# Attention on one Trainium2 core: the turned weights' high part meets both parts of the values in one matmul

### Which function is being tuned?

```python
def _L0_attn_ref(x, Wq, bq, Wk, bk, Wv, bv, Wo, bo):     # 32 sequences of 36 patches + 128 texts, 256 wide
    q, k, v = (split(x @ Wq.T + bq), split(x @ Wk.T + bk), split(x @ Wv.T + bv))   # 16 heads of 16
    scores = jnp.einsum('bhqd,bhkd->bhqk', q, k) / jnp.sqrt(jnp.float32(HEAD_DIM))
    scores = jnp.where(mask, scores, jnp.float32(NEG))   # causal
    attn = jax.nn.softmax(scores, axis=-1)
    out = jnp.einsum('bhqk,bhkd->bhqd', attn, v)
    return out.transpose(0, 2, 1, 3).reshape(batch, seq, D_MODEL) @ Wo.T + bo

h = _L0_tok_ref(x, L0_tok_W)                             # patches -> 36 rows a picture
h = jnp.concatenate([h, txt], axis=1)
h = h + _L0_attn_ref(_layernorm(h, axis=-1), ...)
h = h + _L0_ffn_ref(_layernorm(h, axis=-1), ...)         # two shared experts, two of eight routed ones
```

### Which lines change?

In the attended values of the text rows, the high part of the turned weights meets HI and LO of the values side by side in one matmul, twice as wide, with results in separate columns of PSUM (`text_out[:, :, HI]` and `[:, :, LO]`). The low part of the weights meets HI alone and is added to the HI columns. The patch rows' own product (`eT_pp`) stays as it was and moves to other columns. ScalarE copies the LO columns to SBUF (`o_sum`) and signals `o_low`; VectorE waits for it, adds the HI columns to it, and multiplies the sum by the reciprocals. The reciprocals read the HI columns alone, since the low part's 17th column is zero.

```diff
--- before.py
+++ after.py
@@ -248,6 +248,8 @@
         sc_p = ctx.enter_context(nc.psum_tensor("at_scores_p", [P, 2, 512], F32))
         turn = [ctx.enter_context(nc.psum_tensor(f"at_turn{i}", [P, 512], F32)) for i in range(2)]
         x_ps, v_ps = (ctx.enter_context(nc.psum_tensor(n, [P, 512], F32)) for n in ("at_x", "at_v"))
+        text_out = v_ps[:, 0:2 * HG * VW].rearrange("p (h a c) -> p h a c", h=HG, a=2)
+        o_sum = sb("attn_o_sum", [P, HG, HD])
         top_t = sc_p[:, 0, HG * NPATCH:HG * NPATCH + HG]
         w_ps = [sc_p[:, 0], sc_p[:, 1], turn[0][:], turn[1][:]]
 
@@ -257,7 +259,7 @@
         zeros = sb("attn_zeros", [P, ZROWS * D // P])
         names = ("rows_in gap_zeroed centred zeroed rest_zeroed shared_in w_turned w_high w_low bn_done eps_done consts_done "
                  "bigs reduced chain xn_ready xt_done x_hi x_lo x_doubled qk_done qk_hi qk_lo kbd_ready v_done v_hi v_lo "
-                 "s_done maxed shifted exp_done t_done t_hi t_lo o_done inverted o_ready ot_done ot_hi ot_lo wo_done "
+                 "s_done maxed shifted exp_done t_done t_hi t_lo o_done o_low inverted o_ready ot_done ot_hi ot_lo wo_done "
                  "hb_ready h2_ready").split()
         S = {n: sem(n) for n in names}
         h2_stored = [sem(f"h2_stored{i}") for i in range(2)]
@@ -468,16 +470,19 @@
 
                 def attend_text(par, g):
                     for h in range(HG):
-                        product(v_ps[:, h * VW:(h + 1) * VW], lambda p: eT_tt[:, p, h, :],
-                                lambda c: v_t[par][:, c, g * HG + h, :], h == 0, False)
+                        pe.matmul(text_out[:, h, :, :], eT_tt[:, HI, h, :], v_t[par][:, :, g * HG + h, :], start=h == 0, stop=False)
+                        pe.matmul(text_out[:, h, HI, :], eT_tt[:, LO, h, :], v_t[par][:, HI, g * HG + h, :], start=False, stop=False)
 
                 def attend_patches(par, g):
-                    for rows, turned, at in ((slice(0, NPATCH), eT_pp, HG * VW), (slice(0, P), eT_tp, 0)):
-                        for j in range(PAIRS):
-                            pair = v_ps[rows, at + 2 * j * VW:at + 2 * (j + 1) * VW]
-                            mm = product(pair, lambda p: turned[:, p, j, :],
-                                         lambda c: v_p[par][:, c, g * PAIRS + j].rearrange("p h c -> p (h c)"),
-                                         False, at == 0 and j == PAIRS - 1)
+                    for j in range(PAIRS):
+                        at = 2 * HG * VW + 2 * j * VW
+                        product(v_ps[0:NPATCH, at:at + 2 * VW], lambda p: eT_pp[:, p, j, :],
+                                lambda c: v_p[par][:, c, g * PAIRS + j].rearrange("p h c -> p (h c)"), False, False)
+                    for j in range(PAIRS):
+                        pair = slice(2 * j, 2 * j + 2)
+                        values = v_p[par][:, :, g * PAIRS + j].rearrange("p a h c -> p h a c")
+                        pe.matmul(text_out[:, pair, :, :], eT_tp[:, HI, j, :], values, start=False, stop=False)
+                        mm = pe.matmul(text_out[:, pair, HI, :], eT_tp[:, LO, j, :], values[:, :, HI, :], start=False, stop=j == PAIRS - 1)
                     mm.then_inc(S["o_done"], 1)
 
                 def turn_o():
@@ -604,6 +609,11 @@
                         for t in exponents((u + 1) % 2)[1:]:
                             last = exponential(t)
                         last.then_inc(S["exp_done"], 1)
+                    if lagged:
+                        act.wait_ge(S["o_done"], a + 1)
+                        if reached(a, 1):
+                            act.wait_ge(S["o_ready"], a)
+                        act.activation(o_sum[:], text_out[:, :, LO, 0:HD], ACT.Copy).then_inc(S["o_low"], 1)
                     if g == 0 and live:
                         x_high(b + 1, (u // 2 + 1) % 2)
 
@@ -710,14 +720,15 @@
                 def divide(a, g):
 
                     dve.wait_ge(S["o_done"], a + 1)
-                    sets = ((o, inv, v_ps[:, 0:HG * VW], P), (o_p, inv_p, v_ps[0:NPATCH, HG * VW:2 * HG * VW], NPATCH))
-                    for _, r, src, n in sets:
-                        last = dve.reciprocal(r[:], src.rearrange("p (h c) -> p h c", c=VW)[:, :, HD])
-                    last.then_inc(S["inverted"], 1)
+                    patch_out = v_ps[0:NPATCH, 2 * HG * VW:3 * HG * VW].rearrange("p (h c) -> p h c", c=VW)
+                    sets = ((o, inv, o_sum[:], P), (o_p, inv_p, patch_out[:, :, 0:HD], NPATCH))
+                    dve.wait_ge(S["o_low"], a + 1)
+                    dve.reciprocal(inv[:], text_out[:, :, HI, HD])
+                    dve.reciprocal(inv_p[:], patch_out[:, :, HD])
+                    dve.tensor_tensor(o_sum[:], text_out[:, :, HI, 0:HD], o_sum[:], ALU.add).then_inc(S["inverted"], 1)
                     dve.wait_ge(S["inverted"], a + 1)
                     for out, r, src, n in sets:
-                        last = dve.tensor_tensor(out[:, g * GD:(g + 1) * GD].rearrange("p (h c) -> p h c", h=HG),
-                                                 src.rearrange("p (h c) -> p h c", c=VW)[:, :, 0:HD],
+                        last = dve.tensor_tensor(out[:, g * GD:(g + 1) * GD].rearrange("p (h c) -> p h c", h=HG), src,
                                                  r[:].unsqueeze(2).to_broadcast([n, HG, HD]), ALU.mult)
                     last.then_inc(S["o_ready"], 1)
 
```

### What does the profiler show before the change?

One profiled execution on the slowest core, in us unless ns is written; L12 is line 12 of the kernel. 1 busy time (PEld: TensorE's weight loads), 2 busy tenths in 40 slices (PEclk: granted clock), 3 DMA queues, 4 the chain that ended last, 5 costly groups with the idle time before them and its releaser, 6 DMA issues.

```text
span 1891.2 us, 47222 instructions
## 1 busy us (share of the span) xinstructions
PE 1659.4 (88%) x16099; PEld 1386.9 (73%) x16163; DVE 1352.4 (72%) x2702; ACT 825.5 (44%) x1647; POOL 719.6 (38%) x656
## 2 busy tenths in 40 slices
PE   0718999999999999255899999999999999999997
PEld 0606676767767676155688888889888888888886
DVE  0458989898989898668677687756556556556686
ACT  2004555555555555333434376544344344344342
POOL 0067767777676766063565150000000000000476
PEclk9959999999999999555899999999999999999999
DMA  7631010000000010433676374321111111111465
GB/s 172 212 100 49 25 45 24 28 24 38 31 28 24 24 45 25 128 114 114 207 244 228 136 239 142 108 73 46 49 48 47 49 48 47 50 47 48 130 192 177
DMA packets 123598, 170.36 MB, mean 90 GB/s; under 512 B 11916, under 2 KB 107996, under 8 KB 123324
## 3 DMA queue, kind: packets, MB, share of 16 engines
q1 hardware_dynamic: 113708, 142.82, 23.5%
q0 software_dynamic: 9840, 26.88, 4.4%
HBM read 102.55 MB, written 67.11 MB: 90 GB/s over the span
## 4 chain that ended last, share of the span: by engine, by line
PE 46%; DVE 2%; issue 1%; POOL 1%; DMA 1%; ACT 0%; POOLq 0%; DVEq 0%; ACTq 0%
PE f_ps L1448 8%; PE f_ps L1449 8%; PE f_ps L1450 8%; PE f_y L1460 7%; PE f_y L1462 7%; PE f_y L1461 7%; PE f_t L1436 1%; POOL f_arena L1729 1%; DMA f_arena<-y_rows,slot 1%; DMA out_dram<-f_arena 0%; DVE f_hl L1585 0%; DVE w1r L1242 0%; DVE f_arena L1625 0%; DVE f_hh L1583 0%; DVE w2r L1242 0%
## 5 line engine op out<-in xcount | busy, mean ns | idle before, releaser
L620 POOL TENSOR_TENSOR kbd<-qk,head_of 128x1312 f16<-128x1312 f16 x130 | 305.6, 2371 | 121.5 <-DVE qk L670 121.5
L1729 POOL DMA_INDIRECT f_arena<-y_rows,slot x82 | 85.4, 1042 | 678.8 <-DMA y_rows<-f_out 650.3
L1535 ACT ACTIVATE f_hf<-f_ps,b1T_r,scale_r 128x256 f32<-128x256 f32 x384 | 195.7, 559 | 304.0 <-PE f_ps L1450 303.9
L1535 ACT ACTIVATE f_hf<-f_ps,b1T_s,scale_s 128x256 f32<-128x256 f32 (+1 forms) x336 | 169.1, 555 | 226.0 <-PE f_ps L1450 199.2
L1448 PE MATMUL f_ps<-f_xh,w1r 128*128 128x256 f16 x768 | 209.5, 273 | 1.3 <-issue 1.3
L1460 PE MATMUL f_y<-w2r,f_hh 128*128 x768 | 209.5, 273 | 0.0
L1450 PE MATMUL f_ps<-f_xh,w1r 128*128 128x256 f16 x768 | 209.5, 273 | 0.0
L1461 PE MATMUL f_y<-w2r,f_hh 128*128 x768 | 209.5, 273 | 0.0
L1462 PE MATMUL f_y<-w2r,f_hl 128*128 x768 | 209.5, 273 | 0.0
L1449 PE MATMUL f_ps<-f_xl,w1r 128*128 128x256 f16 x768 | 209.5, 273 | 0.0
L1460 PE MATMUL f_y<-w2s,f_hh 128*128 128x256 f16 x656 | 179.8, 274 | 4.1 <-DVE f_out L1606 4.1
(11 more groups left out here) (299 smaller groups left out, 3951.9 us busy)
## 6 DMA issues: line engine op xcount, KB each, us to landing
f_arena<-in_L_ffn_W_r_dram SPq DMA_DIRECT2D x64, 512.0 KB, 5.0
slot_rows<-attn_zeros SPq DMA_DIRECT2D x16, 784.0 KB, 3.3
f_rows<-slot_rows SPq DMA_DIRECT2D x48, 256.0 KB, 2.7
y_rows<-f_out SPq DMA_DIRECT2D x48, 256.0 KB
f_rows<-xn_rows SPq DMA_DIRECT2D x21, 256.0 KB, 5.0
xn_rows<-r_xn SPq DMA_DIRECT2D x41, 128.0 KB, 1.7
base_rows<-r_h SPq DMA_DIRECT2D x41, 128.0 KB, 1.7
f_sent<-xn_rows POOLq DMA_DIRECT2D x41, 128.0 KB, 4.0
```

What stands on the lines that cost most here:

```text
L620: last = g.tensor_tensor(kbd[q][:, part], qk[q][:, 1, part].unsqueeze(1).to_broadcast([P, HG, SEQ]), head_of[:].unsqueeze(2).to_broadcast( ...
L1535: last = act.activation(hf[p % 2][:, j2, 0:cols], pair[p][:, j2, 0:cols], ACT.Gelu, bias=bias_of(2 * p + j2), scale=scale[:, 1:2])
L1729: g.indirect_dma_start(y[q][:, b], None, T["y"][:, :], bass.IndirectOffsetOnAxis(ap=T["slot"][:, which, t:t + 1], axis=0), bounds_check=NT ...
```

### How fast was the old version?

| | before |
|---|---|
| median of 3 runs | 1890.81 us (1888.55 to 1891.96) |
| profiled execution, its own time | 1893.03 us |
| its span | 1891.2 us |
| 300 to 640 us, inside attention: waits of VectorE for TensorE at the division | 14.4 us in 35 |
| the same stretch: waits of VectorE for ScalarE at the turned inputs | 8.0 us in 17 |
| 150 to 450 us: PE busy, DVE busy, ACT busy, POOL busy | 287.87, 270.94, 162.64, 218.24 of 300 us |
| granted TensorE clock in that stretch | 1.00 |

### What was predicted before the run?

VectorE and TensorE were taken to bound attention together. A pair loses 0.3 us in the odd step and gains 0.15 us in the even one; 32 pairs cost 5 us, giving 1896 us, range 1886 to 1909 us.

### What happened to the run time?

The edit cost 3.0% of the run time.

| | before | after |
|---|---|---|
| median | 1891.13 us (1888.55 to 1891.96, 4 runs) | 1947.95 us (1938.57 to 1954.90, 4 runs) |
| profiled execution, its own time | 1893.03 us | 1944.96 us |
| its span | 1891.2 us | 1943.2 us |
| ratio | | 1.030, 95% interval 1.0252 to 1.0347 |

The forecast was 1896 us in a range of 1886 to 1909 us. The medians are 57 us apart, the spans of the two profiled executions 52.0 us, and in these the difference lies in attention: the first division is at 164.0 us in the trace of before and at 162.0 us in that of after, the last but one at 758.8 and 809.1 us. Between these marks lie 31 pairs of steps, so a pair takes 19.19 us before and 20.87 us after. Behind the last mark the two differ by 1.7 us.

A forecast was written before the change was run, and what follows sets the result against it.

The forecast's parts named there:

- the price of the division after the addition: VectorE's division: after ScalarE's copy (0.33 us) and an addition of 0.27 us, it ends about 0.3 us later in both steps.
- the reads from SBUF shorten the multiplications: Strongest other side: with wide matmuls costing no more, odd step loses only 0.15 us, even gains 0.3 us; 1886 us.
- Nothing else in the program moves.: Whole program: beyond the attention pairs' 0.15 us each, 5 us over 32 pairs, no other time changes.
- what the matmuls give: TensorE's attended values: 12 of 48 small matmuls removed, others wider, taking 0.28 us off a step.
- the balance without the hold: Attention pair: odd step loses 0.3 us, even step gains 0.15 us; 0.15 us a pair, 5 us over 32 pairs.

### Why was the prediction wrong?

The change widened some of the attended values' matmuls and dropped 12 of 48 a step; in exchange ScalarE copies the second result from PSUM to SBUF, and VectorE adds the first to it there before the division's multiplication. Attention goes in 32 pairs of an odd and an even step, and GpSimd's product runs beside the division in the odd one. The forecast was 5 us more, 1896 us; measured were 1947.95 us against 1891.13, 57 us more.

- **The main cause of the measured time is one VectorE multiplication whose two operands now both lie in SBUF while GpSimd runs a product that reads SBUF.** It waits for GpSimd's instruction to end: it takes 1.23 us in place of 0.29 us in every odd step but the last, which no such product overlaps, and 2.85 us at the first division. With the sum written to PSUM instead, and all else as in the changed kernel, it took 0.29 us and the kernel 1895.71 us. With nothing changed in the kernel before but that operand (the multiplication read a tile of ones in SBUF in place of the text rows' attended values), it took 1.49 us in the odd steps and the kernel 1936.18 us. The rule fits the page "SBUF — State Buffer" of the Trainium skill, section "Who interferes with whom": a VectorE instruction with two SBUF inputs contends with a GpSimd instruction that reads SBUF, while one with at most one SBUF input outside the 2-port modes does not. This case's traces agree: 1.23 us with both inputs in SBUF, and 0.29 us with one of them in PSUM, in the midst of the same GpSimd product.
- **Failed step: the price of the division after the addition.** The forecast took the multiplication at its old 0.29 us or less ("the reads from SBUF shorten the multiplications" stood in its other side), counting the addition and copy alone. It read rows of TensorE, VectorE and ScalarE, but none of GpSimd, and did not ask what GpSimd did at that time, nor in which memory its operands would lie. In the trace of before the division's multiplication at 403.11 us already fell into GpSimd's product (399.75 to 404.46 us) and took 0.29 us all the same, its operand being in PSUM:

```profile
399.75 4.71 POOL L620 TENSOR_TENSOR kbd<-qk,head_of 128x1312 f16<-128x1312 f16 x2 [3.87 <-DVE qk L670]
```

- **Failed step: "Nothing else in the program moves."** The clock moved. The hold makes TensorE idle for 1.44 us in the odd step, and in 18 of the 30 pairs before the last the granted clock then fell to 0.50 (1.2 GHz of 2.4) for a stretch; most of them took 21.0 to 21.2 us in place of 20.0. With five matmuls whose result nobody reads put into that wait, the clock stayed at 1.00 and the kernel took 1921.86 us. The Trainium skill's page "TensorE: Matmul & The Clock Gate", section "HAM oscillation — how this bites in real kernels", tells of TensorE falling back to the half rate again and again in a loop with waits between bursts of matmuls; the trace agrees that the fall follows the wait, here one of 1.44 us, where the page's are of about 3 to 5 us. With waits of 1.17 us (the kernel before with that one operand in SBUF) it fell in 6 of the 30 pairs before the last.
- **Right: what the matmuls give.** 0.28 us a step were forecast; in the trace 1.40 us became 1.13 us. With the new matmuls alone, without copy and addition (so that the product of the weights' high part with the values' low part is left out), the kernel took 1875.85 us, 15.8 us below the kernel before beside it, and a pair took 0.53 us less.
- **Right in kind, and in size partly by luck: the balance without the hold.** Copy and addition against the matmuls saved were to cost about 5 us; with the sum in PSUM they cost 4.1 us (1895.71 against 1891.61). The forecast was 0.3 us lost in the odd step and 0.15 us gained in the even one. In the mean of 30 pairs, the time from the odd step's division to the even one's grew from 9.73 to 10.03 us, and that from the even to the odd fell from 9.42 to 9.17 us. So the loss was 0.30 us as forecast, but the gain 0.25 us, and the pairs account for only 1.7 us of the 4.1.

So the 57 us are about 4 us of copy and addition against the matmuls saved, 26 us of the held multiplication at full clock (1921.86 less 1895.71), and 26 us of the lower clock that this brings on (1947.95 less 1921.86). One instruction that is 0.94 us longer in each pair made the pair 1.7 us longer.

### What carries over to other kernels?

When a change moves an operand of a VectorE `tensor_tensor` from PSUM to SBUF, lay that instruction beside GpSimd's timeline: if both of its inputs are then in SBUF and GpSimd is reading SBUF, its duration is no longer its own but at least the rest of GpSimd's instruction. Keeping one input in PSUM removed 52 us here. And where TensorE's idle time in a loop grows, look at the granted clock of the result before pricing the wait, since here the slower clock cost as much again as the held multiplication at full clock.

### What did the runs show of the hardware that was not expected?

- A VectorE multiplication of 128x128, 0.29 us by itself, took 1.23 or 1.49 us inside a GpSimd product of 2.37 us and ended 0.15 us behind it. At the first division of the changed kernel it let the boundary between two such products pass and took 2.85 us. With each GpSimd product split into four instructions of 0.70 us it took 0.71 us in the odd steps, getting in between two of them, and up to 1.16 us in the even ones, letting a boundary pass. What decides whether it gets in at a boundary stays open.
- The lower clock came with waits of TensorE of little over 1 us, once in some 20 us. Between the first pair of steps and the last, 17 of 29 pairs had it with 1.44 us idle in each (the changed kernel), 6 with 1.17 us (the kernel before with that one operand in SBUF), and none with 0.92 us (GpSimd's products split in four) or with 0.53 us (the sum in PSUM). The four kernels differ in more than the wait, and the counts come from one profiled execution each.
- Five extra matmuls of 128x512 in that wait of the changed kernel took 26 us off the time, and the spread of four runs fell from 16.3 us (1938.57 to 1954.90) to 0.9 us (1921.56 to 1922.47). The changed kernel's slower runs were those of lower granted clock (0.927 in the mean of the fastest run, 0.918 in that of the slowest).
